# Moving the last two exponential tiles' sums from VectorE to TensorE in a gated cross-attention block

**Trace summary.** One profiled execution on the slowest core, in us unless ns is written; L12 is line 12 of the kernel. 1 busy time (PEld: TensorE's weight loads), 2 busy tenths in 40 slices (PEclk: granted clock), 3 DMA queues, 4 the chain that ended last, 5 costly groups with the idle time before them and its releaser, 6 DMA issues.

```text
span 627.2 us, 10368 instructions
## 1 busy us (share of the span) xinstructions
PE 587.5 (94%) x3348; PEld 277.8 (44%) x3349; DVE 459.8 (73%) x714; ACT 360.5 (57%) x482; POOL 156.0 (25%) x189
## 2 busy tenths in 40 slices
PE   6899998999999999999999999999999969499995
PEld 3344553333332522342443243252234358299995
DVE  2797996878888689869868888968996982513332
ACT  1345766666766477756556766647775336245661
POOL 1766874000000061103016102006210210502222
PEclk9999999999999999999999999999999989779999
DMA  8800999999300000005000002200000730423320
GB/s 261 284 2 6 360 376 376 376 375 376 113 1 18 18 1 18 13 7 217 1 17 17 0 17 81 70 0 0 0 0 0 253 100 2 145 75 93 95 77 23
DMA packets 37785, 66.82 MB, mean 107 GB/s; under 512 B 3093, under 2 KB 11510, under 8 KB 37624
## 3 DMA queue, kind: packets, MB, share of 16 engines
q1 hardware_dynamic: 32990, 57.76, 26.8%
q0 software_dynamic: 2384, 6.31, 2.7%
q10 hardware_dynamic: 2378, 2.34, 1.4%
HBM read 20.89 MB, written 43.28 MB: 102 GB/s over the span
## 4 chain that ended last, share of the span: by engine, by line
PE 69%; DVE 14%; POOL 6%; issue 6%; ACT 3%; ACTq 1%; DMA 1%; DVEq 0%; POOLq 0%
PE bank L838 22%; PE pairbank L824 17%; PE bank L1016 7%; PE pairbank L1025 6%; PE bank L856 3%; DVE region L1231 3%; DVE region L1236 3%; POOL region L522 3%; PE pairbank L782 2%; PE pairbank L783 2%; POOL rows L525 2%; ACT region L604 2%; PE bank L795 1%; PE bank L849 1%; PE bank L878 1%
## 5 line engine op out<-in xcount | busy, mean ns | idle before, releaser
L604 ACT ACTIVATE region<-pairbank,key_bias,sim_scale 128x1024 f32<-128x1024 f32 (+1 forms) x208 | 241.7, 1202 | 139.3 <-PE pairbank L824 123.4
L1231 DVE TENSOR_TENSOR region<-region 128x1024 f32<-128x1024 f32 (+1 forms) x176 | 219.9, 1249 | 34.2 <-ACT region L604 28.1
L838 PE MATMUL bank<-region,v 128*64 128x512 f32 (+1 forms) x832 | 201.9, 605 | 1.5 <-ACT region L604 1.4
L824 PE MATMUL pairbank<-q_now,kT 64*128 64x512 f16 (+1 forms) x1248 | 154.8, 378 | 4.8 <-ACT region L604 4.5
L824 PEld LDWEIGHTS pairbank<-q_now,kT 64*128 64x128 f16 (+1 forms) x1248 | 51.9, 95 | 126.6 <-ACT region L604 60.4
L838 PEld LDWEIGHTS bank<-region,v 128*64 128x64 f32 (+1 forms) x832 | 50.3, 136 | 105.0 <-issue 99.6
L1016 PE MATMUL bank<-region 128*128 128x128 f32 x368 | 50.2, 295 | 7.1 <-ACT region L674 3.6
L518 POOL TENSOR_TENSOR st_w<-st_w,minus_half 128x4 f32<-128x4 f32 x4 | 4.1, 1035 | 205.5 <-DVE st_w L1271 205.5
L1016 PEld LDWEIGHTS bank<-region 128*128 128x128 f32 x368 | 48.9, 209 | 9.3 <-ACT region L674 5.8
L1236 DVE RECIPROCAL region<-bank 128x512 f32<-128x512 f32 x15 | 50.2, 3350 | 0.0
L499 POOL TENSOR_TENSOR inv_norm<-norm_sq,minus_half 128x8 f32<-128x8 f32 x29 | 48.6, 1676 | 2.5 <-POOL norm_sq L496 0.2
(11 more groups left out here) (227 smaller groups left out, 620.6 us busy)
## 6 DMA issues: line engine op xcount, KB each, us to landing
tokens_by_expert<-empty_rows SPq DMA_DIRECT2D x8, 4369.0 KB, 33.8
region<-tokens_by_expert SPq DMA_DIRECT2D x18, 257.0 KB, 2.8
q_now<-q_later SPq DMA_DIRECT2D x12, 256.0 KB, 2.2
rows<-in_x SPq DMA_DIRECT2D x4, 512.0 KB, 10.2
w_first<-in_L_ffn_W SPq DMA_DIRECT2D x1, 2048.0 KB, 15.3
q_later<-in_L_ffn_W SPq DMA_DIRECT2D x1, 2048.0 KB, 7.6
kT<-in_L_ffn_W SPq DMA_DIRECT2D x2, 1024.0 KB, 7.2
region<-tokens_by_expert ACTq DMA_DIRECT2D x5, 257.0 KB, 3.2
```

Of the source, the lines that this page charges most:

```text
L604: act.activation(probs[k % NP][0:r, :], pairbank[k % 2][0:r, :], ACT.Exp, bias=key_bias[0:r, kt:kt + 1], scale=sim_scale[0:r, :]).then_inc ...
L824: last = pe.matmul(pairbank[k % 2][0:r, i * QB:(i + 1) * QB], kT[channels, pair, of_key, kt * P:kt * P + r], q_now[channels, 2 * pair + of ...
L838: last = pe.matmul(bank[pair % 2][i * D:(i + 1) * D, :], v[0:r, kt, h * D:(h + 1) * D], probs[k % NP][0:r, i * QB:(i + 1) * QB], start=(kt ...
L1231: dve.tensor_tensor(acc[0:r, :], acc[0:r, :], probs[k % NP][0:r, :], ALU.add).then_inc(psum_added, 1)
```

**Timings so far.**

| what | value |
|---|---|
| median of three runs | 627.73 us (627.72 to 628.21) |
| profiled execution | 629.1 us, span 627.2 us |
| PE busy | 587.5 us (94%) |
| DVE busy | 459.8 us (73%) |
| ACT busy | 360.5 us (57%) |
| mean granted TensorE clock | 0.983 of full |

**Computes.**

```python
q, k = l2norm(q) * q_scale, l2norm(k) * k_scale
sim = jnp.einsum('bhid,bhjd->bhij', q, k) * SCALE
attn = jax.nn.softmax(sim.astype(jnp.float32), axis=-1)
out = jnp.einsum('bhij,bhjd->bhid', attn, v)          # (1, 8, 2048, 64)
out = out.transpose(0, 2, 1, 3).reshape(b, n, INNER)
x = x + tanh(g_xattn) * stable_layernorm(out @ Wo, g_out)
h = gelu(x_n @ W1[idx] + b1[idx])                     # idx: the token's expert
x = x + tanh(g_ffn) * (h @ W2[idx] + b2[idx]) * score
```

**Change tried.** The last two tiles of exponentials of the last pair of the last block (steps 50 and 51) are no longer added to `psums` by VectorE. TensorE multiplies them by ones and accumulates them in `bank[2]`, where the product of `psums` with ones is added last. This whole accumulation now stands ahead of the projection of the first three pairs; before, one of that projection's four tiles stood ahead of the denominators. ScalarE's wait for the sums is lowered by two.

```diff
+    UNSUMMED = 2
@@ ScalarE, before the loads of the first token tiles
-            act.wait_ge(psum_added, NQB * STEPS + NP)
+            act.wait_ge(psum_added, NQB * STEPS + NP - UNSUMMED)
@@ TensorE, after the last step of attention
             pe.wait_ge(attn_ready, last * PAIRS + (PAIRS - 1) + 2)
+            pe.wait_ge(rden_ready, last * PAIRS + PAIRS)
+            for k in range(STEPS - UNSUMMED, STEPS):
+                r = rows_of(k % KT)
+                for i in range(2):
+                    pe.matmul(bank[2][i * D:(i + 1) * D, :], ones[0:r, 0:D], probs[k % NP][0:r, i * QB:(i + 1) * QB],
+                              start=(k == STEPS - UNSUMMED), stop=False)
+            pe.wait_ge(psum_added, NQB * STEPS + NP - UNSUMMED)
+            for i in range(2):
+                ins = pe.matmul(bank[2][i * D:(i + 1) * D, :], ones[:, 0:D],
+                                psums[(PAIRS - 1) % 2][:, i * QB:(i + 1) * QB], start=False, stop=True)
+            ins.then_inc(den_ready, 1)
             project_first_pairs(range(1))
-            denominators(last, PAIRS - 1, False)
             project_first_pairs(range(1, TQ))
@@ VectorE, add_probs(blk, k)
-                if kt == 0:
+                if kt == 0 or (isinstance(blk, int) and blk * STEPS + k >= NQB * STEPS - UNSUMMED):
                     return
```

**Predicted.** The prediction took VectorE and then ScalarE to bound the stretch ahead of the hidden layer. Its terms summed as 627.73 - 2.3 - 1.4 = 624.0 us; it gave 624.2 us, between 622.9 and 626.0.

**Outcome.** Faster: a run takes 0.58% less time than it did.

The changed kernel took 625.0 us (median of 8 runs, 622.57 to 625.46) where the kernel before took 627.83 us (median of 8, 626.12 to 629.46). The ratio is 0.9942, with a 95% interval of 0.9923 to 0.9960, that is 3.6 us less by the ratio (2.5 to 4.8). The profiled execution took 625.46 us with a span of 623.7 us, against 629.1 and 627.2 us before. Single times of one kernel lie up to 3.3 us apart, as much as the gain itself, so the sizes of its parts are read from stretches of the trace. Medians are taken over every execution, while the ratios compare fast ones alone, so that two slow executions (1192.19 us for the kernel before in the experiments' series, 866.94 us for the kernel with filler matmuls) are not in them.

What follows compares the result with a forecast made beforehand.

Steps and rivals of the forecast that it cites:

- What bounds the stretch: Before the hidden layer: VectorE's last additions and first_tiles, then ScalarE's token loads and weight copies; TensorE idles until 510.44 us.
- The first term: Ahead of the hidden layer: without two additions first_tiles ends 2.66 us earlier, ScalarE's loads and the layer start 2.3 us earlier.
- The second term: First hidden layer on TensorE: idle time falls to about 1.3 us; at upper clock it takes about 2.0 us, 1.4 less.
- The chain behind: Behind the first hidden layer: everything follows in one chain.
- The way to a slower time: The end follows the last pair's projection, starting 1.1 us later, through VectorE's epilogue and routing: 628.9 us; chance of slower 0.03.
- The sum: Whole kernel: 627.73 - 2.3 - 1.4 = 624.0 us, put at 624.2 as some of the second gain was uncertain.

**Why the prediction was right, and which terms were off.**

The main cause of the measured gain (625.0 against 627.83 us, ratio 0.9942, 0.9923 to 0.9960) is that two additions of 1.33 us each no longer stand on VectorE ahead of the small program that finds the first expert tiles. ScalarE's loads, its weight copies and the first hidden layer hang on that program, and the layer started 2.64 us earlier after the start of the additions (17.00 instead of 19.64 us). With the two additions kept on VectorE as idle work and all else as changed, the kernel took 627.49 us, ratio 1.0002: the whole gain was gone, the clock's part with it, as TensorE again idled 3.57 us ahead of the layer. The second part is TensorE's clock: TensorE idled 2.10 instead of 3.56 us ahead of the first hidden layer, which ran at full clock and took 2.02 instead of 3.46 us.

Point by point:

- **What bounds the stretch.** The prediction read it from the chain of waits: additions, `first_tiles`, loads, weight copies, hidden layer. This held in every run but one: with two additions fewer and one projected tile put back ahead of the denominators, the denominators took the additions' place. The page's shares alone (TensorE busy 94%) would have said that moving work to TensorE costs time; in this stretch TensorE was waiting.
- **The first term, 2.3 us: its size was off.** The prediction set three accumulations at 3.2 us, by 1.08 us for one alone, and so put them at 498.9 us, 0.4 us behind `first_tiles`, and made the denominators the later of ScalarE's two waits. Back to back they took 2.75 us (496.01 to 498.76), because the products overlap at their ends (the third began 0.17 us before the second had ended); the denominators came 0.14 us ahead of `first_tiles`, and nearly the full 2.66 us of the two additions arrived, 2.64 us. The loads began at 499.13 us, where the prediction said 499.1, but that agreement is luck: this profiled execution had reached the additions 0.38 us later than that of the kernel before. With one projected tile put back ahead of the denominators they did become the later wait, and the hidden layer started 1.41 us later than in the changed kernel. So the two parts of the change belong together, though with the order changed and all additions kept the layer's start did not move (19.66 us after the first addition, 19.64 in the kernel before).
- **The second term, 1.4 us.** This held: 1.44 us in the trace. The idle time was 2.10 us, not the 1.3 us that the prediction gave. It had the last pair's projection end near 506.5 us as before; but this projection waits for VectorE's normalisation, which stands behind `first_tiles` and moved forward with it (from 501.14 to 498.88 us), and the projection ended at 505.87 us. That the clock held all the same was left open as uncertain, and no row of the kernel before said which idle time it bears: with 3.16 us, in the kernel with one projected tile ahead of the denominators, it fell. With 12 filler matmuls in the idle time of the kernel before, and nothing else changed, the layer also took 2.02 us and the kernel 625.89 us, ratio 0.9966 (0.9949 to 0.9983).
- **The chain behind.** It was said to follow in full, and it nearly did: counted from the additions, 4.09 us ahead in the routing and 3.95 us at the last expert's product.
- **The way to a slower time**, an end that follows the last projection through VectorE's epilogue (628.9 us), did not happen: that projection began at 503.98 us, where the prediction had 504.6, and was done sooner than before. With the order alone changed this epilogue began 3.45 us later and the kernel was still faster than before, ratio 0.9967.
- **The sum.** The terms in full made 3.7 us less or 624.0, and 624.2 us was given; the median is 625.0 and the trace's terms make 4.1 us, so the forecast was too small by the trace and too large by the median. By the medians the gain is 2.8 us, by the ratio 3.6 (2.5 to 4.8). Both 3.7 and 4.1 us lie inside that interval, so the times neither confirm the terms nor split them. No run had the earlier loads with the clock held low, so the 2.64 us were measured alone only as a start time in the trace, not as a time of the kernel.

On the additions, the Trainium skill ("VectorE: DVE Perf Modes", the section on the TRN2 errata) gives (N + 151) / 0.96 ns for an fp32 `tensor_tensor` addition of N columns; by this formula the estimate for 1024 columns is 1224 ns. The trace agrees: 1225 ns at the median of the six additions of the kernel before. The last tile with only 66 rows took 1216 ns, so its addition was no cheaper to keep.

**What to carry to other kernels.**

Take a bounded stretch apart by what the next stage really waits for: here it was a small program queued behind sums that it does not need, and an engine that is 94% busy over the span was free just there. When a stage waits for two things, move both, and check which comes last afterwards. Where TensorE idles for several microseconds ahead of work on the path, count the slow clock in the price of the wait: shortening the gap, filling it, or moving the wait ahead of work with slack each left the first hidden layer 1.44 us shorter in the traces here.

**What the runs showed of the hardware.**

The granted clock follows the idle time ahead of a stretch, but not strictly. Idle times of 0.59, 0.89 and 2.10 us ahead of the first hidden layer left it at 2.02 us (clock 1.00, or 2.4 GHz); 3.16 and 3.39 us made it 2.85 and 2.89 us, with the layer behind it at 2.31 and 2.27; and 3.56 and 3.57 us, nearly the same, gave 3.46 and 2.02 us for the two layers in one profile (the kernel before) and 3.75 and 3.75 us in another (the changed kernel with both additions kept on VectorE as idle work). These are the windows of the latter, idle time and first layer:

```profile
506.26:509.83 3.57, 0.00 (x1) 0.03 (x1) 3.43 (x15) 2.45 (x5) 1.04 (x1) 0.86 0.54 147
509.83:513.40 3.57, 3.57 (x17) 3.57 (x18) 3.41 (x12) 0.00 (x0) 0.00 (x0) 0.50 0.00 0
```

The mean of 0.86 in the first says that the clock fell within the idle time; 0.50 is the lower level, 1.2 GHz, throughout. The fall can also come when TensorE is working again. With the additions removed but one projected tile ahead of the denominators, the clock was 1.00 over the 3.16 us of idle time and over the layer's first 0.78 us (509.42 to 510.20 us), and 0.50 from 510.60 us to its end at 512.27. The Trainium skill ("TensorE: Matmul & The Clock Gate", Part 1) names two states of the clock gate, 4/8 (1.2 GHz) and 8/8 (2.4 GHz). The trace agrees: the layer at 0.50 takes 3.75 us and at 1.00 it takes 2.02, and the times between are layers in which the clock changed.

The same is seen later, behind the wait for the routing, and it may be a part of the scatter of the times, though no run shows that. In the two profiles of before and after, the second hidden layer there took 3.77 us; in the profiles of the five other kernels it took 2.04 or 2.05 us. That is 1.7 us for this layer alone, as large as some of the effects sought, in a stretch whose instructions no change made here touches. From the first of the late experts' products to the last it was 75.92 and 76.04 us in the profiles of before and after, and between 73.08 and 74.11 us in the five others. A comparison of two single profiles has to check that they agree on this stretch, as those of before and after do.
